# W_ih in one transfer per tile, the first gi on chip, and a copy moved to block 2, in a GRU with routed experts

## The chip, the cores and the metric

One core of a Trainium2 chip runs the whole program. The metric is the device time of one execution in microseconds, the median of several runs.

## The reference, cut to what matters

A GRU runs over T = 1024 steps for B = 4 sequences with D = 1024 features; each of its outputs goes through a router that picks two of eight experts (low rank, 128), and the result is added to x.

```
def cell(h, x):
    gi = x @ W_ih + b_ih
    gh = h @ W_hh + b_hh
    i_r, i_z, i_n = split(gi, 3); h_r, h_z, h_n = split(gh, 3)
    r = sigmoid(i_r + h_r); z = sigmoid(i_z + h_z)
    n = tanh(i_n + r * h_n)
    h_new = (1 - z) * n + z * h
    return h_new, h_new
hs = scan(cell, cond_2048, x over time)
# router: softmax(hs / |hs| @ router_w), top 2, renormalized to combine
out = x + sum over e of combine[:, e] * (hs @ Wa[e] @ Wb[e])
```

All is float32. W_ih and W_hh are 1024 x 3072, 12.6 MB each; x is 16.8 MB.

## The kernel before

The steps can't be run side by side, since each needs the h of the one before. What can be done ahead is gi, and the kernel does it in blocks of TB = 64 steps: while the steps of block n run on TensorE, the gi of block n + 1 is computed between them (`project` for block 1, `project_products` from block 2 on) and written to a scratch in HBM, from which `load_gi` brings it back in chunks of CH = 4 steps, two chunks ahead. DVE and ACT do a step's gates, POOL keeps the lists of the experts, SP issues nearly all transfers. Each engine has its own program, and semaphores order them; a semaphore wait holds everything behind it on that engine.

Block 0's gi has no steps to stand between, so it is computed up front, and W_hh is prepared at the same time. That stage is what the change rewrites:

- `load_x(blk)` on SP brings one block of x (64 steps, 4 sequences, 1 MB) into `x_raw` in 16 transfers: for each of NQ = 4 feature groups j and each sequence b, 32 partitions with 2 pieces of 1 KB. DVE transposes it chunk by chunk into `x_t` (`transpose_x`, counted by `xt_ready`).
- `load_wide(i)` on SP brings W_ih tile i of 24 as four transfers (one for each j, 32 partitions of 2 pieces of 2 KB). A tile is four columns of 128 by two chunks of 128 rows; c counts chunks, NC = 8. There are WR = 3 buffers `wide`, and tile i + 3 is loaded when TensorE has done tile i (`gi_done`).
- `project_wide(i)` on TensorE multiplies tile i with `x_t` into four banks of PSUM (`first_banks`), 256 columns each. When four tiles have gone by, four columns are whole.
- `evict_first` on ACT adds the bias and writes the four columns to `first_stage` (in `wb_x`, the tile called expert_b in the profile); SP stores them with one transfer of 512 KB into `gi_dram` (gi_scratch). TensorE's next four columns wait for `gi_read`.
- W_hh comes on POOL's queue in 32 pieces of 384 KB (128 partitions of 3 KB). ACT and DVE split each into three bf16 parts (`w_high`, `w_rest_ready`, `w_middle`, `w_low`); the evictions stand between the pieces in ACT's program, after every fifth or sixth one.
- POOL then clears the expert lists (`lists`, from a blank in the tile gi). SP, once all columns are stored (`first_out`) and the lists are clear, issues `load_gi(0, 0)` and `load_gi(0, 1)`, and behind them eight copies of Wa into another layout (`wa_dram`, 512 KB each, HBM to HBM) and one copy of x rows, which the experts need from block 6 on (`wa_out`).

Then the steps begin: TensorE goes on when W_hh is ready (`w_low`), and DVE's sum of gh and gi in the first step of a chunk waits for that chunk's `gi_in`. From block 2 on `load_half` brings 256 KB of W_ih at a time for `project_products`, three buffers in turn; x of block n + 2 is loaded at step X_LOAD = 56 of block n by the same `load_x`.

Of the kernel before, what the change touches and what calls it, by code (L numbers as in the profile page):

```python
# [102 lines left out]
def recurrence(nc, x, h_start, w_ih, w_hh, b_ih, b_hh, router_w, w_a, w_b, out, gi_dram, route):  # L103
# [26 lines left out]
    WR = 3  # L130
    WL = 2
    XDMA = DMA * NQ * B
# [14 lines left out]
    with ExitStack() as ctx:  # L147
# [25 lines left out]
        w_i = [proj[:, (2 + s) * 2 * HT:(3 + s) * 2 * HT].rearrange("p (c n) -> p c n", n=P) for s in range(WR)]  # L173
# [8 lines left out]

        wide = [proj[:, (2 + s) * 2 * HT:(3 + s) * 2 * HT].rearrange("p (c n) -> p c n", c=2) for s in range(WR)]
        first_stage = [wb_x[:, s * COLS:(s + 1) * COLS] for s in range(4)]
# [87 lines left out]
        first_banks = [ps_i[0], ps_i[1], ps_r, ps_y]  # L272
# [11 lines left out]
        cleared = sem("cleared")  # L284
# [4 lines left out]
        w_i_in = [sem(f"w_ih_in{s}") for s in range(WR)]  # L289
# [125 lines left out]
        def _(sp):  # L415
            def load_x(blk):
                for j in range(NQ):
                    for b in range(B):
                        src = x[b, bass.ds(blk * TB, TB), j * GW:(j + 1) * GW]
                        sp.dma_start(x_raw[j * Q:(j + 1) * Q, b, :, :],  # L420
                                     src.rearrange("(q i) f -> i q f", i=Q)).then_inc(x_in, DMA)
# [105 lines left out]
            for m in range(WR):  # L527
                load_wide(m)
# [28 lines left out]
            for e in range(E):  # L557
                sp.dma_start(wa_dram[e * P:(e + 1) * P, :].rearrange("p (c r) -> p c r", r=P),
                             w_a[e, :, :].rearrange("(c p) r -> p c r", p=P)).then_inc(wa_out, DMA)
            sp.dma_start(h_lists[DUMMY:DUMMY + P, :], x[0, 0:P, :]).then_inc(wa_out, DMA)  # L560
# [105 lines left out]
        def _(pool):  # L666
# [15 lines left out]

            for n in range(PIECES):
# [5 lines left out]

            blank = gi_all[:, :, :].rearrange("p s f -> p (s f)")[:, 0:ROWS // P * REC]\  # L690
                .rearrange("p (r w) -> p r w", w=REC)
            link(nc.gpsimd.iota(blank.bitcast(I32), [[0, ROWS // P], [0, REC]], base=FAR, channel_multiplier=0))
            link(nc.gpsimd.memset(blank[:, :, 1:2], 0.0))
            pool.dma_start(lists.rearrange("(p r) w -> p (r w)", p=P), blank.rearrange("p r w -> p (r w)"))\
                .then_inc(lists_clear, DMA)
# [924 lines left out]
```

## Time and profile before

| what | us |
|---|---|
| median of 3 runs | 9643.99 (9634.99 to 9645.88) |
| the profiled execution | 9650.36 |
| its span | 9648.6 |
| TensorE busy in it | 9574.9 (99%) |
| first matmul of W_ih | 20.15 |
| first matmul of the steps | 140.43 |
| matmul of the next step | 156.06 |

The profile is one execution on the chip. The span runs from its first instruction to its last; PE is TensorE's matmuls, PEld its weight loads, SPq the transfers that SP issues, DMA a transfer that something waits for. A busy time is the sum over an engine's instructions. In a timeline a row joins instructions of one kind; its duration runs from the first start to the last end, and matmuls overlap, so the next row starts before the end of the one above. A time to landing runs from the issue to the last byte.

### The profile page before, as it was taken

To read this page: it belongs to the slowest core of one execution; us is meant where nothing else is said; L and a number is where in the kernel's file an instruction comes from. 1 tells how busy PE (TensorE), PEld (TensorE's weight loads), DVE (VectorE), ACT (ScalarE), POOL (GpSimd) and SP (SyncE) were. 2 spreads that over 40 slices of the span, in tenths; PEclk is the share of its full clock that TensorE was granted. 3 is DMA by queue.
4 is the path that set the end of the run, shared out by engine and by line. 5 is a ranking of instruction groups with operands and counts; after the bars stand their busy time and mean duration, and the time that the engine had idled before them with its cause. 6 is when DMAs were issued, how large, how long until landed. Compare 5 with 4: busy or idle time off the path is not lost.

```text
span 9648.6 us, 543874 instructions
## 1 busy us (share of the span) xinstructions
PE 9574.9 (99%) x246424; PEld 7573.1 (78%) x246424; DVE 5882.6 (61%) x30339; ACT 1209.9 (13%) x4955; POOL 491.5 (5%) x1142
## 2 busy tenths in 40 slices
PE   7999999999999999999999999999999999999999
PEld 4568887888787888878888878888788778888676
DVE  5666666666666666566666666656665566656664
ACT  2111111111111111111111111111111111111111
POOL 1000000000000000000000000000000000000100
PEclk9999999999999999999999999999999999999999
DMA  7232222222222223333333333333333333333343
GB/s 191 81 91 63 62 69 61 65 60 65 66 61 67 59 64 83 80 80 78 76 82 81 80 76 75 83 81 79 82 74 82 79 82 80 76 78 79 87 99 90
DMA packets 1208078, 759.53 MB, mean 79 GB/s; under 512 B 850224, under 2 KB 996144, under 8 KB 1205744
## 3 DMA queue, kind: packets, MB, share of 16 engines
q1 hardware_dynamic: 1181424, 646.76, 27.1%
q0 software_dynamic: 24336, 77.98, 3.6%
q8 instruction: 1930, 31.62, 1.4%
q14 instruction: 388, 3.18, 0.1%
HBM read 566.37 MB, written 184.88 MB: 78 GB/s over the span
## 4 chain that ended last, share of the span: by engine, by line
PE 97%; SPq 1%; DMA 1%; DVE 0%; issue 0%; ACT 0%; DVEq 0%
PE gh_ps L1360 82%; PE gi_ps L1429 11%; PE y_ps L1469 1%; PE y_ps L1482 1%; PE gi_ps L1382 1%; SPq L420 1%; PE route_ps L1442 1%; DMA projection<-in_L_cond_W_ih 1%; PE gi_ps L1400 0%; PE gh_ps L1560 0%; PE gi_ps L1469 0%; PE gi_ps L1482 0%; DMA projection<-w_ih_by_partition 0%; PE gi_ps L1546 0%; PE route_ps L1400 0%
## 5 line engine op out<-in xcount | busy, mean ns | idle before, releaser
L1360 PE MATMUL gh_ps<-w_hh_parts,h_parts 128*12 128x288 bf16 (+1 forms) x196608 | 8424.2, 326 | 11.2 <-DVE h_parts L1010 7.5
L1360 PEld LDWEIGHTS gh_ps<-w_hh_parts,h_parts 128*12 128x12 bf16 x196608 | 6097.0, 88 | 1719.3 <-issue 91.0
L959 DVE STREAM_TRANSPOSE gh<-gh_ps 128x288 f32<-128x288 f32 (+1 forms) x2048 | 1197.1, 585 | 2156.4 <-PE gh_ps L1360 2117.2
L1429 PE MATMUL gi_ps<-projection 128*32 128x128 f32 x37632 | 1411.1, 273 | 3.4 <-DMA projection<-w_ih_by_partition 3.3
L1429 PEld LDWEIGHTS gi_ps<-projection 128*32 128x32 f32 x37632 | 1209.4, 110 | 190.2 <-DMA projection<-w_ih_by_partition 4.9
L1276 ACT ACTIVATE gate<-pre 128x24 f32<-128x24 f32 (+1 forms) x2048 | 473.5, 231 | 6963.0 <-DVE pre L972 6963.0
L965 DVE TENSOR_REDUCE gh_sum<-gh 128x36 f32<-128x108 f32 (+1 forms) x2048 | 652.6, 319 | 71.1
L980 DVE TENSOR_TENSOR h_cand<-h_cand,gate 128x12 f32<-128x12 f32 (+1 forms) x2048 | 361.2, 176 | 436.7 <-ACT gate L1276 436.2
L1279 ACT ACTIVATE cand<-h_cand 128x12 f32<-128x12 f32 (+1 forms) x2048 | 445.4, 217 | 932.7 <-DVE h_cand L983 932.7
L992 DVE TENSOR_TENSOR zn<-one_minus_z,cand 128x12 f32<-128x12 f32 (+1 forms) x2048 | 360.1, 176 | 249.6 <-ACT cand L1279 7.2
L1005 DVE TENSOR_TENSOR h_parts<-shared,h_parts 128x12 bf16<-128x12 f32 (+1 forms) x2048 | 359.9, 176 | 217.9 <-DVE shared L1000 6.7
L972 DVE TENSOR_TENSOR pre<-gh_sum,gi 128x24 f32<-128x24 f32 (+1 forms) x2048 | 393.5, 192 | 97.0 <-DMA gi<-gi_scratch 7.6
L998 DVE TENSOR_TENSOR h_parts<-zn,zh 128x12 bf16<-128x12 f32 (+1 forms) x2048 | 358.8, 175 | 73.6 <-DVE zn L992 0.2
L1010 DVE TENSOR_TENSOR h_parts<-h_rest,h_parts 128x12 bf16<-128x12 f32 (+1 forms) x2048 | 359.1, 175 | 72.7 <-DVE h_rest L1007 3.3
L983 DVE TENSOR_TENSOR h_cand<-h_cand,gi 128x12 f32<-128x12 f32 (+1 forms) x2048 | 359.1, 175 | 71.9
L1007 DVE TENSOR_TENSOR h_rest<-shared,h_parts 128x12 f32<-128x12 f32 (+1 forms) x2048 | 347.1, 170 | 2.8 <-issue 2.8
L974 DVE TENSOR_TENSOR h_cand<-gh_sum,b_hh_candidate 128x12 f32<-128x12 f32 (+1 forms) x2048 | 346.6, 169 | 0.2 <-issue 0.2
L987 DVE TENSOR_TENSOR zh<-gate,shared 128x12 f32<-128x12 f32 (+1 forms) x2048 | 345.6, 169 | 0.0
L1000 DVE TENSOR_TENSOR shared<-zn,zh 128x12 f32<-128x12 f32 (+1 forms) x2048 | 345.4, 169 | 0.0
L985 DVE TENSOR_SCALAR one_minus_z<-gate 128x12 f32<-128x12 f32 (+1 forms) x2048 | 344.4, 168 | 0.0
L834 POOL DMA_INDIRECT out<-shared,small x56 | 89.3, 1594 | 3561.5 <-ACT shared L1302 3098.1
L732 POOL TENSOR_SCALAR small<-small 128x1 f32<-128x1 f32 x33 | 7.8, 235 | 3621.8 <-DVE taken L1039 3328.1
(167 smaller groups left out, 2474.7 us busy)
## 6 DMA issues: line engine op xcount, KB each, us to landing
projection<-w_ih_sums SPq DMA_DIRECT2D x672, 256.0 KB, 3.1
projection<-w_ih_by_partition SPq DMA_DIRECT2D x504, 256.0 KB, 2.8
gi<-gi_scratch SPq DMA_DIRECT2D x256, 192.0 KB
gi_scratch<-gi_stage SPq DMA_DIRECT2D x360, 128.0 KB, 2.4
shared<-wa_by_partition SPq DMA_DIRECT2D x58, 512.0 KB, 4.7
expert_b<-in_L_ffn_Wb SPq DMA_DIRECT2D x58, 512.0 KB
x_raw<-expert_rows_of_h SPq DMA_DIRECT2D x228, 128.0 KB
projection<-in_L_cond_W_ih SPq DMA_DIRECT2D x192, 128.0 KB, 3.6
```

Of the source, the lines that this page charges most:

```text
L959: nc.vector.transpose(gh[k][:, :, :, :], ps[k][sp_][:, 0:GATES * n * Q].rearrange("p (q c i) -> p q c i", q=GATES, i=Q))\
L965: nc.vector.tensor_reduce(gh_sum[k][:, :, :, :].rearrange("p q c b -> p (q c) b"), gh[k][:, :, :, 0:SPLIT * B].rearrange("p q c (s b) -> p ...
L972: nc.vector.tensor_tensor(pre[k][:, :, :, :], gh_sum[k][:, 0:2, :, :], x_gates, ALU.add)\
L980: nc.vector.tensor_tensor(r_cand[k][:, :, :], h_cand[k][:, :, :], gate[k][:, 0, :, :], ALU.mult)\
L983: nc.vector.tensor_tensor(cand_in[k][:, :, :], r_cand[k][:, :, :], x_cand, ALU.add)\
L992: nc.vector.tensor_tensor(zn[k][:, :, :], omz[k][:, :, :], cand[k][:, :, :], ALU.mult)\
L1005: nc.vector.tensor_tensor(h_parts[:, sp_, c0:c1, 1, :], ring[now][:, c0:c1, :], h_parts[:, sp_, c0:c1, 0, :], ALU.subtract).then_inc(chain, 1)
L1010: nc.vector.tensor_tensor(h_parts[:, sp_, c0:c1, 2, :], h_rest[k][:, :, :], h_parts[:, sp_, c0:c1, 1, :], ALU.subtract).then_inc(parts_rea ...
L1276: nc.scalar.activation(gate[k][:, :, :, :], pre[k][:, :, :, :], ACT.Sigmoid)\
L1279: nc.scalar.activation(cand[k][:, :, :], cand_in[k][:, :, :], ACT.Tanh)\
L1360: ins = nc.tensor.matmul(ps[k_out][t % 2][j * Q:j * Q + SPLIT * B, 0:GATES * (o1 - o0) * Q], h_parts[:, (t - 1) % 2, c, :, :].rearrange("p ...
L1429: ins = nc.tensor.matmul(ps_i[(pair + BANK[s]) % 2][j * Q:(j + 1) * Q, 0:COLS // 2], w_half[q % WH][:, c, j * Q:(j + 1) * Q], x_of[what][: ...
```

## The change

It does four things.

1. A W_ih tile is now eight columns by one chunk: 128 partitions with 4 KB each, in a single transfer. There are WIDE = 2 buffers instead of 3. Eight columns are gathered in four banks, two columns in a bank, and the groups of eight change between two sets of four banks; the second set is `ps`, which the steps use later. Its four memsets on DVE go, and TensorE waits for that group's evictions before the steps instead.
2. x comes in 8 transfers of 128 KB for a block, one for each sequence and half, over 128 partitions; this `load_x` serves all 16 blocks.
3. ACT evicts eight columns at three places, after the pieces 10, 21 and 32 of W_hh, into two tiles of four columns (`first_rows`), and copies from there the gi of the first 8 steps into the tile gi (`turn_first`), so that `load_gi(0, 0)` and `load_gi(0, 1)` fall away. The lists' blank lies in that tile, so POOL clears the lists ahead of W_hh.
4. The copies of Wa and of the x rows go to block 2, one at every fourth step (`copy_a`).

```diff
 def load_x(blk):
-    for j in range(NQ):
-        for b in range(B):
-            src = x[b, bass.ds(blk * TB, TB), j * GW:(j + 1) * GW]
-            sp.dma_start(x_raw[j * Q:(j + 1) * Q, b, :, :],
-                         src.rearrange("(q i) f -> i q f", i=Q)).then_inc(x_in, DMA)
+    for b in range(B):
+        for q in range(TQ):
+            src = x[b, bass.ds(blk * TB + q * Q, Q), :]
+            sp.dma_start(x_raw[:, b, q, :], src.rearrange("i (j f) -> j i f", j=NQ)).then_inc(x_in, DMA)
...
 def load_wide(i):
-    g, c = i // 4, i % 4 * 2 * Q
-    for j in range(NQ):
-        sp.dma_start(wide[i % WR][j * Q:(j + 1) * Q, :, :],
-                     w_ih[j * GW + c:j * GW + c + 2 * Q, g * 4 * P:(g + 1) * 4 * P]
-                     .rearrange("(c i) n -> i c n", i=Q)).then_inc(w_i_in[i % WR], DMA)
+    g, c = i // NC, i % NC
+    sp.dma_start(wide[i % WIDE], w_ih[:, g * GC * P:(g + 1) * GC * P]
+                 .rearrange("(j c i) n -> c j i n", j=NQ, i=Q)[c, :, :, :]).then_inc(wide_in[i % WIDE], DMA)
+
+def store_first(h):
+    sp.wait_ge(gi_read, 4 * (h + 1))
+    sp.dma_start(gi_dram[:, 4 * h:4 * (h + 1), :].rearrange("p m t -> p (m t)"), first_rows[h % 2])\
+      .then_inc(first_out, DMA)
...
 for m in range(NM):
     sp.wait_ge(gi_done, m + 1)
-    if m + WR < NM:
-        load_wide(m + WR)
+    if m + WIDE < NM:
+        load_wide(m + WIDE)
...
-    if m == 0:
+    if m == NC // 2:
         sp.wait_ge(xt_ready, NC)
         load_x(1)
-    if m % 4 == 3:
-        sp.wait_ge(gi_read, m + 1)
-        sp.dma_start(gi_dram[:, m - 3:m + 1, :].rearrange("p m t -> p (m t)"), wb_x[:, :])\
-          .then_inc(first_out, DMA)
+    if m % NC == 1 and m > NC:
+        for h in range(2):
+            store_first(m // NC * 2 - 2 + h)
+for h in range(2):
+    store_first(NM // 4 - 2 + h)
 sp.wait_ge(first_out, DMA * NM // 4)
-sp.wait_ge(lists_clear, DMA)
-for k in range(2):
-    load_gi(0, k)
...
+    if n == 2 and t % 4 == 2 and t < 4 * (E + 1):
+        copy_a(t // 4)
...
-for k in range(2):
-    for s in range(2):
-        nc.vector.memset(ps[k][s][:, :], 0.0).then_inc(cleared, 1)
...
+def turn_first(h):
+    if h == 0:
+        act.wait_ge(lists_clear, DMA)
+    act.wait_ge(gi_read, 4 * (h + 1))
+    here = first_rows[h % 2].rearrange("p (c t b) -> p c t b", c=4, b=B)
+    for s in range(2):
+        nc.scalar.activation(gi[s][:, h // 2, h % 2 * 4:h % 2 * 4 + 4, :, :],
+                             here[:, :, s * CH:(s + 1) * CH, :], ACT.Copy).then_inc(first_turned, 1)
...
-    for m in range(n * NM // (PIECES + 1), (n + 1) * NM // (PIECES + 1)):
-        if m % 4 == 3:
-            act.wait_ge(gi_done, m + 1)
-            if m > 3:
-                act.wait_ge(first_out, DMA * (m // 4))
-            for k in range(m - 3, m + 1):
-                evict_first(k)
+    for g in range(GATES):
+        if n == PIECES * (g + 1) // GATES:
+            for h in (2 * g, 2 * g + 1):
+                if g:
+                    act.wait_ge(first_out, DMA * 2 * g)
+                    act.wait_ge(first_turned, 4 * g)
+                for k in range(4 * h, 4 * (h + 1)):
+                    evict_first(k)
+                turn_first(h)
+act.wait_ge(first_turned, 2 * NM // 4)
+for s in range(2):
+    act.sem_inc(gi_in[s], DMA)
...
-pe.wait_ge(cleared, 4)
+pe.wait_ge(gi_read, 2 * GC)
```

How the programs of the engines read at the start. On SP, at the very start, before (the numbers behind a transfer are partitions or rows by pieces by elements of the destination, x a count of issues):

```order
L420 DMA x_raw<-in_x 32x2x256 x16
L434 DMA projection<-in_L_cond_W_ih 32x2x512 x12
L532 DMA gh<-in_cond 4x4x32 [waits rows_cleared]
L532 DMA gh<-in_cond 4x4x32 x7
L535 DMA router<-in_L_ffn_router_w 128x8x8
```

On SP at the same place now, up to the first two stores:

```order
L424 DMA x_raw<-in_x 128x1x256 x8
L436 DMA projection<-in_L_cond_W_ih 128x1x1024 x2
L539 DMA gh<-in_cond 4x4x32 [waits rows_cleared]
L539 DMA gh<-in_cond 4x4x32 x7
L542 DMA router<-in_L_ffn_router_w 128x8x8
L436 DMA projection<-in_L_cond_W_ih 128x1x1024 [waits gi_done] x5
L424 DMA x_raw<-in_x 128x1x256 [waits xt_ready]
L424 DMA x_raw<-in_x 128x1x256 x7
L436 DMA projection<-in_L_cond_W_ih 128x1x1024 [waits gi_done] x5
L442 DMA gi_scratch<-expert_b 128x1024 [waits gi_bank_read]
L442 DMA gi_scratch<-projection 128x1024 [waits gi_bank_read]
```

Sixteen and twelve issues have become eight and two, block 1's x stands behind the fifth W_ih reload, and the first stores stand behind the reload of tile 11.

On ACT, before, from the sixth piece of W_hh on (w_hh_parts are the bf16 parts, expert_b the staged columns):

```order
L1259 ACTIVATE w_hh_parts<-shared 128x768 [waits w_hh_in1]
L1262 ACTIVATE w_hh_parts<-shared 128x768 [waits w_rest_ready]
L1232 ACTIVATE expert_b<-gi_ps,gi_bias 128x256 [waits gi_done]
L1232 ACTIVATE expert_b<-gi_ps,gi_bias 128x256
L1232 ACTIVATE expert_b<-route_ps,gi_bias 128x256
L1232 ACTIVATE expert_b<-y_ps,gi_bias 128x256
```

On ACT now, at the eleventh piece, where the first eight columns are evicted:

```order
L1283 ACTIVATE w_hh_parts<-shared 128x768 [waits w_hh_in2]
L1286 ACTIVATE w_hh_parts<-shared 128x768 [waits w_rest_ready]
L1246 ACTIVATE expert_b<-gi_ps,gi_bias 128x256 [waits first_columns_done] x4
L1256 ACTIVATE gi<-expert_b 128x64 [waits gi_bank_read,lists_clear]
L1256 ACTIVATE gi<-expert_b 128x64
L1246 ACTIVATE projection<-route_ps,gi_bias 128x256 [waits first_columns_done] x2
L1246 ACTIVATE projection<-y_ps,gi_bias 128x256 [waits gi_done] x2
L1256 ACTIVATE gi<-projection 128x64 [waits gi_bank_read]
L1256 ACTIVATE gi<-projection 128x64
```

The evictions moved from every fifth or sixth piece to every eleventh, and each four of them are followed by two copies into gi.

## Rows read from the trace of the kernel before

**Rows 1.** The page: the chain that ended last, by engine.

```profile
PE 97%; SPq 1%; DMA 1%; DVE 0%; issue 0%; ACT 0%; DVEq 0%
```

**Rows 2.** Busy us by stretch: PE, PEld, DVE, ACT, POOL; granted clock, DMA share, GB/s.

```profile
140.00:160.00 20.00, 15.11 (x340) 9.90 (x336) 7.81 (x34) 3.75 (x9) 0.00 (x0) 0.86 0.81 179
160.00:180.00 20.00, 20.00 (x461) 11.26 (x456) 13.34 (x62) 2.16 (x9) 0.00 (x0) 0.97 0.68 213
```

**Rows 3.** Waits, 0 to 165 us: waiter <- releaser, total, times, longest.

```profile
ACT expert_b L1232 <- PE y_ps L1400: 46.5, 6, 12.4
PE gi_ps L1400 <- DMA projection<-in_L_cond_W_ih: 45.6, 10, 20.2
...
DVE pre L972 <- DMA gi<-gi_scratch: 7.6, 1, 7.6
...
PE gh_ps L1360 <- DVE h_parts L1010: 4.9, 1, 4.9
```

**Rows 4.** TensorE's timeline, 0 to 165 us: start, duration, what, idle before.

```profile
20.15 3.64 PE L1400 MATMUL gi_ps<-projection 128*32 128x256 f32 x32 [20.15 <-DMA projection<-in_L_cond_W_ih]
...
66.88 1.94 PE L1400 MATMUL gi_ps<-projection 128*32 128x256 f32 x32
...
70.34 1.94 PE L1400 MATMUL gi_ps<-projection 128*32 128x256 f32 x32
...
140.43 7.98 PE L1360 MATMUL gh_ps<-w_hh_parts,h_parts 128*12 128x288 bf16 x192
...
156.06 5.61 PE L1360 MATMUL gh_ps<-w_hh_parts,h_parts 128*12 128x288 bf16 x72 [4.89 <-DVE h_parts L1010]
```

**Rows 5.** DMA, 49 to 52 us: all packets, then by queue (q0 POOL's, q1 SP's).

```profile
DMA packets 291, 1.25 MB, mean 416 GB/s; under 512 B 51, under 2 KB 51, under 8 KB 291
...
q0 software_dynamic: 180, 0.92, 74.2%
q1 hardware_dynamic: 111, 0.33, 28.2%
```

**Rows 6.** DMA, 41 to 44 us.

```profile
DMA packets 470, 0.74 MB, mean 247 GB/s; under 512 B 94, under 2 KB 122, under 8 KB 470
...
q1 hardware_dynamic: 470, 0.74, 106.8%
```

**Rows 7.** DMA issues, 14 to 20 us: count, KB each, median us to landing.

```profile
gh<-in_cond SPq DMA_DIRECT2D x8, 2.0 KB
router<-in_L_ffn_router_w SPq DMA_DIRECT2D x1, 32.0 KB, 9.2
```

**Rows 8.** SP's issues in its timeline, 0 to 165 us.

```profile
0.80 7.45 SPq L420 DMA_DIRECT2D x_raw<-in_x  x16
...
44.42 0.42 SPq L551 DMA_DIRECT2D gi_scratch<-expert_b  x1
...
151.62 12.96 SPq L558 DMA_DIRECT2D wa_by_partition<-in_L_ffn_Wa  x8
```

**Rows 9.** SP's issues around step 56 of block 1.

```profile
1244.84 10.33 SPq L420 DMA_DIRECT2D x_raw<-in_x  x16
1255.22 0.43 SPq L464 DMA_DIRECT2D projection<-w_ih_by_partition  x1
...
1259.80 0.32 SPq L464 DMA_DIRECT2D projection<-w_ih_by_partition  x1
```

**Rows 10.** Line 1429, the products of block 2 on: its idle time, times.

```profile
  DMA projection<-w_ih_by_partition: 8.2, 11
```

**Rows 11.** The page's groups: ACT's gates (busy, mean ns, idle before).

```profile
L1276 ACT ACTIVATE gate<-pre 128x24 f32<-128x24 f32 (+1 forms) x2048 | 473.5, 231 | 6963.0 <-DVE pre L972 6963.0
```

**Rows 12.** POOL's timeline where it clears the lists.

```profile
121.27 1.48 POOL L692 IOTA gi<- 128x530 int32 x1
...
123.44 0.60 POOL L694 DMA_DIRECT2D expert_lists<-gi  x1 [0.30 <-POOL gi L693]
```

More of the change, by code:

```diff
@@ L129, in recurrence @@
     VOPS = 10
-    WR = 3
     WL = 2
-    XDMA = DMA * NQ * B
+    XDMA = DMA * TQ * B
+    WIDE = 2
+    GC = 2 * NQ
     HALF = 512
@@ L181, in recurrence @@
         partial = sb("gi_partial", [P, COLS // 2])
-        wide = [proj[:, (2 + s) * 2 * HT:(3 + s) * 2 * HT].rearrange("p (c n) -> p c n", c=2) for s in range(WR)]
-        first_stage = [wb_x[:, s * COLS:(s + 1) * COLS] for s in range(4)]
+        wide = [proj[:, (3 + s) * FB:(4 + s) * FB] for s in range(WIDE)]
+        first_rows = [wb_x[:, :], proj[:, 2 * FB:3 * FB]]
+        first_stage = [rows_[:, s * COLS:(s + 1) * COLS] for rows_ in first_rows for s in range(4)]
         stage = [sb(f"gi_stage{s}", [P, COLS]) for s in range(2)]
@@ L271, in recurrence @@
         banks = [ps_y, ps_i[1]]
-        first_banks = [ps_i[0], ps_i[1], ps_r, ps_y]
+        first_banks = [[ps_i[0], ps_i[1], ps_r, ps_y], [ps[k][s] for k in range(2) for s in range(2)]]
         z_banks = [ps_i[0], ps_i[1], ps_y, ps_r]
@@ L288, in recurrence @@
         xt_ready = sem("xt_ready")
-        w_i_in = [sem(f"w_ih_in{s}") for s in range(WR)]
+        wide_in = [sem(f"w_ih_rows_in{s}") for s in range(WIDE)]
+        w_i_in = [sem(f"w_ih_in{s}") for s in range(WL)]
         w_half_in = [sem(f"w_half_in{s}") for s in range(WH)]
@@ L526, in _ @@
             load_x(0)
-            for m in range(WR):
+            for m in range(WIDE):
                 load_wide(m)
@@ L681, in link @@
                 pool.wait_ge(work, links[0])
-            for n in range(PIECES):
-                if n >= RAW:
-                    pool.wait_ge(w_high, n - RAW + 1)
-                    pool.wait_ge(w_rest_ready, n - RAW + 1)
-                pool.dma_start(w_raw[n % RAW], piece(w_hh, n)).then_inc(w_in[n % RAW], DMA)
             blank = gi_all[:, :, :].rearrange("p s f -> p (s f)")[:, 0:ROWS // P * REC]\
@@ L695, in _ @@
                 .then_inc(lists_clear, DMA)
+            for n in range(PIECES):
+                if n >= RAW:
+                    pool.wait_ge(w_high, n - RAW + 1)
+                    pool.wait_ge(w_rest_ready, n - RAW + 1)
+                pool.dma_start(w_raw[n % RAW], piece(w_hh, n)).then_inc(w_in[n % RAW], DMA)
             def count_up(tile, pattern, base, step):
@@ L1073, in add_w @@
                     for s in range(2):
-                        dve.wait_ge(w_i_in[s], (NM // WR + pair + 1) * (DMA * NQ))
+                        dve.wait_ge(w_i_in[s], (pair + 1) * (DMA * NQ))
+                    if pair == 0:
+                        dve.wait_ge(first_out, DMA * NM // 4)
                     dve.wait_ge(w_sum_out, pair * 4 * DMA)
@@ L1389, in project_wide @@
             def project_wide(i):
-                g, c0 = i // 4, i % 4 * 2
-                pe.wait_ge(w_i_in[i % WR], (i // WR + 1) * (DMA * NQ))
+                g, c = i // NC, i % NC
+                pe.wait_ge(wide_in[i % WIDE], (i // WIDE + 1) * DMA)
                 if g == 0:
-                    pe.wait_ge(xt_ready, c0 + 2)
-                for k in range(4):
-                    if c0 == 0 and g:
-                        pe.wait_ge(gi_read, (g - 1) * 4 + k + 1)
-                    for c in range(2):
-                        for j in range(NQ):
-                            ins = nc.tensor.matmul(
-                                first_banks[k][j * Q:(j + 1) * Q, 0:COLS],
-                                wide[i % WR][:, c, k * P + j * Q:k * P + (j + 1) * Q],
-                                x_t[:, c0 + c, :, :].rearrange("p t b -> p (t b)"),
-                                start=(c0 + c == 0), stop=(c0 + c == NC - 1))
+                    pe.wait_ge(xt_ready, c + 1)
+                for k in range(GC):
+                    if c == 0 and g > 1:
+                        pe.wait_ge(gi_read, (g - 2) * GC + k // 2 * 2 + 2)
+                    for j in range(NQ):
+                        ins = nc.tensor.matmul(
+                            first_banks[g % 2][k // 2][j * Q:(j + 1) * Q, k % 2 * COLS:(k % 2 + 1) * COLS],
+                            wide[i % WIDE][:, k * P + j * Q:k * P + (j + 1) * Q],
+                            x_t[:, c, :, :].rearrange("p t b -> p (t b)"),
+                            start=(c == 0 and k % 2 == 0), stop=(c == NC - 1), skip_group_check=True)
+                    if c == NC - 1 and k in range(1, GC - 1, 2):
+                        ins.then_inc(first_done, 1)
                 ins.then_inc(gi_done, 1)
```

32 lines of the change are left out of this document (18 added, 14 removed).

## The prediction

> **What bounds the kernel now.** First the chain on the page: 97% of it is TensorE's work [rows 1]. So only time in which TensorE waits, or work taken from it, can move the end. Then the table of stretches: from 160 us on TensorE is busy in full, and its idle time lies before that [rows 2]. That is the part which the change rewrites; the 1024 steps behind it are one row of matmuls nearly without a gap, and whatever moves the moment at which the steps begin moves the end by as much. The waits of the first 165 us say what ends that idle time: TensorE waits 45.6 us for W_ih tiles and 4.9 us for h_parts in step 0, which DVE makes late because its first sum waits 7.6 us for gi; ACT is held 46.5 us by TensorE's columns, which costs nothing as long as W_hh is ready in time [rows 3]. TensorE's own timeline gives the work. A tile of W_ih takes 3.46 us from start to start (66.88 to 70.34); 24 tiles begin at 20.15, and step 0 follows the last at 140.43. Behind step 0's matmuls the 4.89 us stand before the row at 156.06 [rows 4]. The point to move is therefore 140.4 + 4.9 = 145.3 us: a kernel whose steps start at T without that second wait ends T - 145.3 later than this one.
>
> **The transfers that TensorE waits for.** Two stretches show how fast the 16 DMA engines are. From 49 to 52 us they are full (74.2 + 28.2%), mostly with W_hh, which fills 128 partitions a transfer, and move 416 GB/s, 26 each [rows 5]. From 41 to 44 us they are just as full with W_ih and x alone, 32 partitions a transfer, and move 247 GB/s, 15.4 each [rows 6]. So the shape of a transfer decides its pace, and W_ih in its old shape is poor.
>
> **The new shape.** The change puts a tile of 512 KB into one transfer: 128 partitions, 4 KB in one piece each. Taken as a wide transfer like W_hh's, that is 512 KB at 416 GB/s = 1.3 us, and W_ih would stop being a bound. But the source is not a plain 128 rows: it is 4 groups (j) of 32 rows (i), with 256 rows from group to group, and 4 is its outermost count; x's new transfers are the same, 4 by 32 by 256. Every large transfer of the kernel before has 16, 32, 64, 128 or 1024 outermost on both sides. If the work is dealt out to the engines by the outermost counts of the two sides, 4 against 128, four engines carry the whole of W_ih and of x, and twelve look on. The trace has one group with 4 outermost on both sides, gh<-in_cond (4x4x32): 2 KB a transfer, too small for a pace. It is given no time to landing, where the router's load issued right behind it has one, 9.2 us [rows 7]. That is a hint that it was dealt out otherwise, no more.
>
> The Trainium skill, "DMA: Bandwidth & Descriptors", section "Why a DMA increments its semaphore by 16 and not by 1", states that a transfer runs on the largest number of engines, up to 16, that divides the slowest count of both its sides as the instruction carries them; here that is 4. By that rule the sum is the slow one below, and by the pace of W_hh's shape alone it is the first rival. No row here shows the rule for a large transfer.
>
> I take four engines as likeliest: a group is the outermost thing in the pattern, and no row shows a large transfer spread wider than its outermost counts allow.
>
> **The sum on those four engines.** They carry a sixteenth of W_hh like all others, and all of W_ih and x. One of them moves between 26 GB/s (the uncrowded stretch) and 15.4 GB/s (the crowded one). I take 18, nearer to the crowded stretch: there, too, several engines fill a small set of partitions in the same order at the same time, and the four shares of a tile start together and run down their 32 partitions in step.
> - W_ih: 24 tiles, 524 KB / (4 x 18 GB/s) = 7.3 us each, 175 us (121 at 26; 204 at 15.4). TensorE's 3.46 us and the reissue, 0.42 us by the store of the same size [rows 8], hide beside the other buffer's transfer.
> - x of blocks 0 and 1, 1.05 MB each: 14.6 us each, 29 in all (20; 34).
> - W_hh: 32 transfers of 384 KB; a sixteenth of 12.6 MB is 0.79 MB, at 26 GB/s 30 us.
> - gi stores, four of the six before the last tile: 4 x 524 KB / 16 at 26 GB/s = 5 us; the list clearing, moved ahead of W_hh on POOL's queue, 265 KB / 16: 0.7 us.
> - the first transfer's start 2 us (first issue at 0.80 [rows 8]); landing of the last tile 1 us, its matmuls 3.5 us.
>
> Sum: 2 + 29 + 175 + 30 + 5.7 + 4.5 = 246 us, against 145.3: **+101 us**. At 26 GB/s it is 2 + 20 + 121 + 30 + 5.7 + 4.5 = 183, +38; at 15.4 it is 2 + 34 + 204 + 30 + 5.7 + 4.5 = 280, +135.
>
> **The same shape inside the blocks.** x for blocks 3 to 15 is loaded at step 56 of blocks 1 to 13, on the queue that also brings TensorE its half tiles. In block 1 the sixteen old issues run 10.33 us from 1244.84, the next half tile is issued at 1255.22, and TensorE is done with the buffer before it, and so comes to that half tile, at 1259.80, where SP reissues [rows 9]. Now there are eight issues, but on four engines the bytes, from about 1245.8 on, end 14.6 us later at 1260.4, the half tile lands some 1.1 us behind them, at 1261.5, and TensorE stands 1.7 us: x 13 blocks, **+23 us** (nothing at 26 GB/s, where it lands at 1256.9; 1263.9, 4.1 us and +54 in all at 15.4). What such a wait looks like is there already: 11 waits, 8.2 us in the whole trace [rows 10].
>
> **Edits that I cost at nothing, and their cover.** The second wait of step 0 goes, since ACT writes eight steps' gi on chip and no transfer stands before DVE's first sum; its 4.9 us are in the 145.3. ACT adds 12 copies of 128x64, about as long as its gates, 0.23 us each [rows 11], 2.8 us in the 46.5 that it waits now; the last two come behind the last tile, beside step 0's first matmuls, which run 7.98 us [rows 4]. Evictions stay 24; in groups of eight they hold W_hh's conversion longer at a time, in a stage that is 100 us longer, so W_hh is ready first. SP's waits for evictions have the next W_ih load queued behind them; the load for tile 11 is issued ahead of the first, and bounded by ACT's idle time the wait costs nothing. POOL's list clearing ahead of W_hh puts its first load back by what it takes from 121.27 on, 2.8 us [rows 12], against the same slack. The four memsets off DVE lay beside TensorE's wait. The experts' copy goes from SP's row at 151.62, 12.96 us for eight [rows 8], to block 2, one in every fourth step: an issue of 1.6 us and 1 MB of traffic ahead of a half tile that is issued 14 us before its use; with that cover gone it would cost 1.6 us x 9 = 14.
>
> **Rivals.**
> 1. *All sixteen engines carry the tile* (faster). For it: the transfer fills 128 partitions as W_hh's does, at 416 GB/s. Then W_ih and x land early, TensorE starts some 4 us sooner (eight issues of x where sixteen took 7.45 us), 24 x 3.46 = 83 us follow from 16 us on, and 2 to 10 us go to a granted clock below 1 (0.86 from 140 to 160 us [rows 2]) and to W_hh beside the two buffers: T = 101 to 109, -36 to -44 us, about 9604. Against it: the shape of the source.
> 2. *Sixteen engines, but two buffers for three.* A pair of tiles takes 3.46 + 0.42 + 1 for the start + 2.5 (half of 416 GB/s beside W_hh) + 1 for landing = 8.4 us, 4.2 a tile: T = 16 + 101 = 117, -28 us, 9616; where W_hh's bursts double the transfer's time it is 5.4 a tile, 147, no change. From 5.4 us a tile on, the third buffer's loss eats the gain.
> 3. *Four engines, in nobody's way* (slower, but little): the sum at 26 GB/s, +38 us, 9682, inside my range.
>
> **How the numbers follow.** Base is the median, 9643.99; the profiled execution took 9650.36 with a span of 9648.6, 6.4 us more, which belongs to both kernels and is left out. Forecast: 9644 + 101 + 23 = 9768 us. A measurement of this kernel tells 0.2%, 19 us, from no change. Chances: four engines 0.80, of it 0.01 within 0.2%; rival 1 0.11; rival 2 0.09, of it 0.04 within 0.2%. So faster 0.16, same 0.05, slower 0.79. Range: the forecast's ends, 9682 less some us of W_hh that hides in gaps, and 9644 + 135 + 54 = 9833 with 12 us for block 0's own loads behind x: 9675 to 9845. The faster fifth is left out.
>
> **What would show it.** Right: a W_ih tile's time to landing above 10 us (two are in the queue), the 16 engines' mean share well under a half for the first 200 us, TensorE waiting over 100 us for W_ih, a half tile late by some us behind each block's x, and no wait of DVE for gi in step 0. Wrong: landing in 2 to 4 us and a first step before 115 us, which is rival 1; landing near 5 us with TensorE waiting at every tile, rival 2. A step 0 that waits for gi or for W_hh would mean that a cover named above is not there.

## The result, and the profile after

| | before | changed |
|---|---|---|
| median, us | 9644.72 (the runs beside the changed kernel's) | 9738.74 (9734.29 to 9743.2, 4 runs) |
| span of the profiled execution | 9648.6 | 9738.8 |
| first matmul of W_ih | 20.15 [rows 4] | 28.49 |
| steps run from | 140.4 + 4.9 = 145.3 [rows 4] | 224.8 |
| half tiles late in the blocks, TensorE's wait | 3.3 | 14.9 |

The changed kernel is slower: ratio 1.0101 (95% interval 1.0089 to 1.0114), +94 us. The forecast was 9768, its range 9675 to 9845.

First the waits of TensorE, ACT and DVE up to 260 us (us in total, times, longest). They answer to [rows 3].

```profile
PE gi_ps L1423 <- DMA projection<-in_L_cond_W_ih: 86.2, 13, 28.5
ACT expert_b L1246 <- PE gi_ps L1423: 76.9, 3, 43.4
...
PE gh_ps L1423 <- DMA projection<-in_L_cond_W_ih: 27.1, 6, 7.9
...
DVE projection L905 <- DMA x_raw<-in_x: 22.1, 1, 22.1
```

TensorE now waits 86.2 + 27.1 = 113.3 us for W_ih tiles, where it waited 45.6. DVE's wait for gi and TensorE's wait for h_parts are gone: no idle time stands before step 1's row at 235.33. TensorE's timeline, first product, first step, second step (start, us, line, operation, count, idle before):

```profile
28.49 3.62 PE L1423 MATMUL gi_ps<-projection 128*32 128x256 f32 x32 [28.49 <-DMA projection<-in_L_cond_W_ih]
...
224.82 7.97 PE L1389 MATMUL gh_ps<-w_hh_parts,h_parts 128*12 128x288 bf16 x192
...
235.33 3.15 PE L1389 MATMUL gh_ps<-w_hh_parts,h_parts 128*12 128x288 bf16 x72
```

So the point that the prediction calls T moved from 145.3 to 224.8, +79.5 us. The stretches say what the DMA engines did meanwhile (from:to, length, busy of PE, PEld, DVE, ACT and POOL, TensorE's granted clock, mean busy share of the 16 DMA engines, GB/s):

```profile
60.00:80.00 20.00, 14.87 (x217) 7.89 (x212) 0.00 (x0) 0.00 (x0) 0.00 (x0) 0.85 0.23 83
80.00:100.00 20.00, 7.98 (x120) 3.94 (x115) 0.00 (x0) 3.65 (x11) 0.00 (x0) 0.74 0.23 89
...
200.00:220.00 20.00, 13.51 (x168) 6.61 (x172) 0.00 (x0) 0.00 (x0) 0.00 (x0) 0.68 0.21 77
```

In these stretches W_hh rests (DVE, which splits it, does nothing); in the last W_ih is alone, in the first two it has block 1's x beside it, in the new shape too. A share of 0.21 to 0.23 is 3.4 to 3.7 of 16 engines, at 23 to 24 GB/s each. The trace's packets agree: from 60 to 80 us SP's queue has four under way at once for 70% of the time and a fifth for 11%. So do its semaphore updates: each transfer of the two new shapes is followed by five (one soon after the issue, four when its data is in), as each of gh<-in_cond is, and each in the old shapes by 16. The last of a W_ih tile's five comes 8.1 to 21.9 us after its issue, 10.9 at the median.

The list of DMA issues up to 240 us (count, KB each, median us from issue to landing) gives no landing for the two new shapes, as it gave none for gh<-in_cond in [rows 7]; those in the old shapes have one. By itself a missing landing proves little: before the change w_ih_by_partition<-projection has none either, whose semaphore has 15.96 updates a transfer in the trace. Above the list are the two queues (packets, MB, share of the 16 engines' time):

```profile
q1 hardware_dynamic: 9792, 19.97, 23.8%
q0 software_dynamic: 2832, 12.88, 19.1%
...
projection<-in_L_cond_W_ih SPq DMA_DIRECT2D x24, 512.0 KB
x_raw<-in_x SPq DMA_DIRECT2D x16, 128.0 KB
```

The rest is inside the blocks. SP's issues around x's load, as in [rows 9], and behind them TensorE's row at the half tile that follows (two timelines):

```profile
1321.03 8.15 SPq L424 DMA_DIRECT2D x_raw<-in_x  x8
1329.22 1.25 SPq L471 DMA_DIRECT2D projection<-w_ih_by_partition  x1
```

```profile
1336.90 0.64 PE L1454 MATMUL gi_ps<-projection 128*32 128x128 f32 x16 [0.96 <-DMA projection<-w_ih_by_partition]
```

The half tile behind x is issued at 1329.22 and used at 1336.90, 7.7 us later, after 0.96 us of waiting; the median of such a transfer is 2.9 us. There are 13 such waits (TensorE's waits in the whole trace, of the kernel before and of the changed one; its weight loads and matmuls together have 33.3 us in 26 now, for the 8.2 in 11 of [rows 10], which so counts most waits twice):

```profile
PE gi_ps L1429 <- DMA projection<-w_ih_by_partition: 3.3, 5, 1.5
```

```profile
PE gi_ps L1454 <- DMA projection<-w_ih_by_partition: 14.9, 13, 1.7
```

That is +11.6 us. 79.5 + 11.6 = 91.1, and the two spans differ by 90.2, the medians by 94.0: nothing else of size is left.

### The profile page after: what moved, and what is told of

Read it like the earlier page. It is cut to its first block, busy times and chain, and to the rows that moved or that the text cites. A ratio compares the mean times of both kernels' runs of the same rounds, so it can differ in the third digit from the quotient of the medians.

```text
span 9738.8 us, 543682 instructions
## 1 busy us (share of the span) xinstructions
PE 9590.8 (98%) x246424; PEld 7544.0 (77%) x246424; DVE 5883.1 (60%) x30335; ACT 1206.5 (12%) x4967; POOL 491.4 (5%) x1142
## 4 chain that ended last, share of the span: by engine, by line
PE 95%; DMA 2%; SPq 1%; DVE 1%; issue 0%; ACT 0%; DVEq 0%
PE gh_ps L1389 80%; PE gi_ps L1454 10%; DMA projection<-in_L_cond_W_ih 1%; SPq L424 1%; DMA projection<-w_ih_by_partition 1%; PE y_ps L1494 1%; PE y_ps L1507 1%; PE gi_ps L1406 1%; PE route_ps L1467 1%; PE gh_ps L1585 0%; PE gi_ps L1423 0%; PE gh_ps L1423 0%; PE gi_ps L1494 0%; PE gi_ps L1507 0%; DVE gh L966 0%
## 5 line engine op out<-in xcount | busy, mean ns | idle before, releaser
L1454 PE MATMUL gi_ps<-projection 128*32 128x128 f32 x37632 | 1413.5, 273 | 15.6 <-DMA projection<-w_ih_by_partition 14.9
```

The lines of the kernel that those rows point to most:

```text
L1454: ins = nc.tensor.matmul(ps_i[(pair + BANK[s]) % 2][j * Q:(j + 1) * Q, 0:COLS // 2], w_half[q % WH][:, c, j * Q:(j + 1) * Q], x_of[what][: ...
```

## The experiments

The theory is that the new shapes run on four DMA engines. Its rivals are sixteen engines, and the two tile buffers. "T" is again the start of the steps, with the wait for h_parts behind step 0 added where there is one.

| kernel | W_ih tile | x | buffers | first product | T | median | ratio to before (95%) |
|---|---|---|---|---|---|---|---|
| changed | 4 groups | 4 groups | 2 | 28.5 | 224.8 | 9738.7 | 1.0101 (1.0089 to 1.0114) |
| w2_halves | 2 by 2 groups | 4 groups | 2 | 33.5 | 317.1 | 9833.1 | 1.0198 (1.0181 to 1.0215) |
| w16_rows | 4 x 32 rows | 4 groups | 2 | 27.4 | 172.7 | 9684.6 | 1.0044 (1.0027 to 1.0060) |
| x16_rows | 4 groups | 32 rows | 2 | 23.3 | 224.8 | 9723.0 | 1.0083 (1.0066 to 1.0100) |
| both16_rows | 4 x 32 rows | 32 rows | 2 | 15.8 | 153.8 | 9650.8 | 1.0010 (1.0001 to 1.0020) |
| both16_late_evict | 4 x 32 rows | 32 rows | 2 | 15.6 | 153.4 | 9654.2 | 1.0011 (1.0002 to 1.0020) |
| both16_gi_back | 4 x 32 rows | 32 rows | 2 | 15.2 | 157.9 | 9662.4 | 1.0019 (1.0010 to 1.0028) |
| both16_three | 4 x 32 rows | 32 rows | 3 | 16.4 | 141.7 | 9641.9 | 0.9997 (0.9988 to 1.0006) |
| after_three | 4 groups | 4 groups | 3 | 27.8 | 201.7 | 9717.1 | 1.0078 (1.0063 to 1.0094) |
| three_late | 4 x 32 rows | 32 rows | 3 | 15.8 | 135.8 | 9636.7 | 0.9994 (0.9985 to 1.0003) |
| natural_tiles | 128 rows | 32 rows | 2 | 27.3 | 148.8 | 9649.7 | 1.0006 (0.9997 to 1.0016) |
| natural_three | 128 rows | 32 rows | 3 | 20.7 | 125.1 | 9624.1 | 0.9982 (0.9973 to 0.9991) |
| before_x4 | as before | 4 groups | 3 | 27.8 | 163.5 | 9679.3 | 1.0036 (1.0024 to 1.0049) |

The medians of the kernel before beside these runs lay between 9641.6 and 9644.7.

In after_three, three_late and natural_three T leaves something out. With one row stage ACT's last evictions wait for a store, DVE's first sum waits 5 us for ACT, and TensorE stands another 1.9 to 2.2 us inside step 0 (natural_three, TensorE's timeline and a wait of DVE):

```profile
133.72 1.07 PE L1421 MATMUL gi_ps<-projection 128*32 128x256 f32 x16 [1.98 <-issue]
```

```profile
DVE pre L989 <- ACTq L1314: 5.0, 1, 5.0
```

By the start of the second step these three are 2.3 to 2.6 us later than T says.

### How many engines: w2_halves

The changed kernel with each tile in two transfers. The bytes are the same, but the outermost count of each is 2.

```diff
-sp.dma_start(wide[i % WIDE], w_ih[:, ...].rearrange("(j c i) n -> c j i n", j=NQ, i=Q)[c, :, :, :])
+for k in range(2):
+    sp.dma_start(wide[i % WIDE][k * 2 * Q:(k + 1) * 2 * Q, :],
+                 w_ih[:, ...].rearrange("(j c i) n -> c j i n", j=NQ, i=Q)[c, k * 2:(k + 1) * 2, :, :])
```

> The changed kernel, but each W_ih tile comes in two transfers of 64 partitions, whose source is 2 groups by 32 rows. Theory (a transfer is dealt out by its outermost counts): two engines carry all W_ih. Each then moves 24 x 64 packets of 4 KB, at the 0.178 us that they took on average in the changed kernel 273 us, with 26 us of x, 43 us of W_hh, 5 us of stores and 7 us around it the steps begin near 354 us, 129 later than the 224.8 of the changed kernel: about 9868 us. Rival (the engines are dealt out otherwise, and the loss comes from two buffers or the new order of work): the same bytes in smaller transfers, within 10 us of the changed kernel's 9739.

Measured: 9833.1, +94 us on the changed kernel, and T 317.1, +92.3. Two smaller transfers in place of a large one cost as much again as the whole change. A stretch of it in which W_ih is alone (columns as above):

```profile
200.00:220.00 20.00, 12.50 (x128) 5.52 (x128) 0.00 (x0) 0.00 (x0) 0.00 (x0) 0.66 0.13 53
```

0.13 of 16 is 2.1 engines, at 25 GB/s each. SP's queue has two packets under way for 95% of this stretch, and each W_ih transfer is followed by three semaphore updates, one early and two late. So the outermost count deals a transfer out, 2 to two engines and 4 to four. Sixteen engines are out, and so is the amount of bytes, which is the same in both kernels. The Trainium skill states the rule for it ("DMA: Bandwidth & Descriptors", "Why a DMA increments its semaphore by 16 and not by 1"); the traces agree with it for 2 and for 4, with shares of 0.13 and 0.23. The size was less than expected (9868, T 354): a packet of 4 KB took 163 ns on average and not the 178 of the changed kernel, which is 23 of the 37 us in T. The rest is open.

### Each transfer in the old manner: w16_rows, x16_rows, both16_rows

W_ih alone, x alone, and both, in transfers to 32 partitions each; all else stays as changed.

```diff
 # w16_rows and both16_rows, load_wide
-sp.dma_start(wide[i % WIDE], ...[c, :, :, :]).then_inc(wide_in[i % WIDE], DMA)
+for j in range(NQ):
+    row = j * GW + c * Q
+    sp.dma_start(wide[i % WIDE][j * Q:(j + 1) * Q, :],
+                 w_ih[row:row + Q, g * GC * P:(g + 1) * GC * P]).then_inc(wide_in[i % WIDE], DMA)
 # x16_rows and both16_rows: load_x as before the change
```

> The changed kernel, but each W_ih tile comes in four transfers of 32 partitions by 4 KB (outermost count 32 on both sides); x stays in its new shape. Theory: W_ih is off the four engines; x still is on them. First tile at 28.5 us as in the changed kernel, 24 x 3.46 = 83 us of matmuls, and one stall of some 12 us behind block 1's x: steps from about 125 to 135 us, about 9640 us with the 11.6 us of late half tiles inside the blocks kept. Rival (two buffers for three, or eight columns by one chunk, is the loss): steps still begin after 200 us, over 9710 us.

> The changed kernel, but x comes in the old 16 transfers of 32 partitions for a block; W_ih stays in its new shape. Theory: four engines lose 26 us of x before the steps, of which 7 come back as their share, and the half tiles inside the blocks are late by 3 us in all and not by 15: steps near 205 us, 9739 - 20 - 12 = 9707 us. Rival (x's shape costs nothing in the blocks, its few late half tiles being there before too): about 9719 us, with the waits of the half tiles still near 15 us.

> The changed kernel with both in transfers of 32 partitions: W_ih in four a tile, x in 16 a block; all else of the change stays (eight columns by one chunk, two buffers, first gi on chip, copies in block 2). Theory: the four engines are the whole loss. First tile near 18 us, 83 us of matmuls, some 10 us of waits while W_hh comes: steps from 110 to 120 us, 25 to 35 us ahead of the kernel before, 9610 to 9620 us. Rival (two buffers for three eat the gain): 5.4 us a tile, steps near 148 us, 9645 us or more.

Measured: 9684.6, 9723.0 and 9650.8. The two shapes together are 88 of the 94 us. But no expectation held as written; of the rivals the one of both16_rows did (two buffers, 9645 or more). Two things were missing from them.

One is x. w16_rows and both16_rows differ in x's shape alone, and by 33.8 us: 18.9 in T, and in the blocks 13.7 (15.0 us of half tiles that come late, against 1.3). In x16_rows, where W_ih keeps four engines, the old x gives only the blocks' part, 15.8 us; T stays at 224.8, though the first product is 5.2 us earlier. Its two queues up to 240 us, to set beside those of the changed kernel above, show the same bytes taking more of the engines' time, (27.5 - 23.8 + 20.3 - 19.1)% of 16 x 240 us = 188 us:

```profile
q1 hardware_dynamic: 10240, 19.98, 27.5%
q0 software_dynamic: 2832, 12.88, 20.3%
```

By the size of the packets 87 us of it are x's own, of 1 KB, and the rest mostly W_ih's and W_hh's: x in 32 partitions slows what runs beside it. That this alone ate the 5 us, and the 20 that x should have left to W_ih on the four engines, no run shows.

The other is that both16_rows does not gain. Sixteen engines bring its tiles, the first product is 4.3 us earlier than before the change, and still T is 153.8, 8.5 later than 145.3. Its waits up to 260 us:

```profile
PE gi_ps L1426 <- DMA projection<-in_L_cond_W_ih: 42.6, 9, 15.8
ACT expert_b L1249 <- PE gi_ps L1426: 38.0, 3, 23.4
...
PE gh_ps L1426 <- DMA projection<-in_L_cond_W_ih: 12.0, 5, 5.9
```

Two causes offer themselves: ACT, which stands 23.4 us before TensorE's group while W_hh rests, and the third buffer, which is gone.

### Which of the two: both16_late_evict and both16_three

```diff
 # both16_late_evict: ACT turns to the groups after pieces 20, 32, 32
-if n == PIECES * (g + 1) // GATES:
+if n == (20, 32, 32)[g]:
 # both16_three: a third buffer in place of the second row stage; SP's stores move with it
-WIDE = 2
+WIDE = 3
-wide = [proj[:, (3 + s) * FB:(4 + s) * FB] for s in range(WIDE)]
-first_rows = [wb_x[:, :], proj[:, 2 * FB:3 * FB]]
+wide = [proj[:, (2 + s) * FB:(3 + s) * FB] for s in range(WIDE)]
+first_rows = [wb_x[:, :], wb_x[:, :]]
...
-if g:
-    act.wait_ge(first_out, DMA * 2 * g)
-    act.wait_ge(first_turned, 4 * g)
+if h:
+    act.wait_ge(first_out, DMA * h)
+    act.wait_ge(first_turned, 2 * h)
```

> As both16_rows (start of the steps 153.8), but ScalarE turns to the first group's eviction after 20 of the 32 pieces of W_hh instead of 10, and to the second and third after all 32 instead of 21 and 32: it no longer stands before TensorE for 23.4 + 14.7 us while W_hh's stream rests. If that rest is what eats the gain, the streams of W_hh and W_ih overlap better and the steps start some 8 us earlier: 9641 to 9645. Rival, two buffers or crowding set the tiles' rate: no change, 9649 to 9653, or later because W_hh then takes its bandwidth from the first tiles.

> As both16_rows, but with three tile buffers as before the change; the second row stage that stood in the third buffer's place is gone, so the second half of each group's eviction waits for the first half's store. If the lost third buffer is what eats the gain, the waits of TensorE for tiles up front (54.6 us in both16_rows) shrink by 10 or more and the steps start at 140 to 146: 9637 to 9643. Rival, the rate is set by crowded transfers and by the rests of W_hh: 9648 to 9656.

Measured: 9654.2 with T 153.4, no change, although ACT's first wait for a group fell to 3.3 us; and 9641.9 with T 141.7. The third buffer gives 12.1 us in T, and the holding of ACT gives nothing. With two buffers the load of a tile starts only when TensorE has read the tile before last, so TensorE's own 3.46 us and the transfer's way follow on one another. In both16_three the last word is no longer W_ih's: its tiles were done at 132.5, and TensorE then waited for the last parts of W_hh, after ACT had stood 26.1 us for the stores of its one stage (TensorE's timeline, then a wait):

```profile
141.74 9.46 PE L1391 MATMUL gh_ps<-w_hh_parts,h_parts 128*12 128x288 bf16 x192 [9.28 <-DVE shared L949]
```

```profile
ACT expert_b L1248 <- DMA gi_scratch<-expert_b: 26.1, 3, 16.3
```

### Does the third buffer help four engines: after_three

The same edit on the changed kernel.

> The changed kernel as it is (each tile one transfer by four groups of 32 rows, x in the new shape), but with three tile buffers and one row stage, as both16_three has them. Theory: four DMA engines carry W_ih, x and their quarter of W_hh and are busy nearly all the time (DMA share 0.22 to 0.23 of sixteen in the stretches in which nothing else runs), so a third buffer only lengthens the queue in front of them: start of the steps 220 to 228 and 9733 to 9743 us, as the changed kernel. Rival: the chain of two buffers (TensorE reads, then the next load starts) sets the tile's rate as in both16_rows, where the third buffer gave 10 us; then 9715 to 9728.

Measured: 9717.1, and T 201.7, 23.1 earlier than 224.8. The theory of this expectation falls. The four engines weren't full, and the forecast's claim that start and reissue hide beside the other buffer was wrong. TensorE's timeline here has what the changed kernel's has not, a row of tiles in which nothing else stands in the way:

```profile
62.89 1.93 PE L1422 MATMUL gi_ps<-projection 128*32 128x256 f32 x32 [0.91 <-DMA projection<-in_L_cond_W_ih]
...
67.88 1.93 PE L1422 MATMUL gi_ps<-projection 128*32 128x256 f32 x32 [1.32 <-DMA projection<-in_L_cond_W_ih]
...
72.88 1.93 PE L1422 MATMUL gi_ps<-projection 128*32 128x256 f32 x32 [1.34 <-DMA projection<-in_L_cond_W_ih]
...
77.88 1.93 PE L1422 MATMUL gi_ps<-projection 128*32 128x256 f32 x32 [1.34 <-DMA projection<-in_L_cond_W_ih]
```

A tile each 5.0 us is 524 KB / 5.0 us = 105 GB/s, 26 GB/s for each of four engines. That is the uncrowded pace of [rows 5], not the 18 of the forecast. Both causes hold, then: four engines set 5.0 us a tile, and two buffers add 23 us (21 by the start of the second step).

With two buffers TensorE's own time stands in the chain, and there it is often more than 3.46 us. Two tiles of the changed kernel, one behind a wait and one behind none:

```profile
200.77 3.64 PE L1423 MATMUL gi_ps<-projection 128*32 128x256 f32 x32 [4.08 <-DMA projection<-in_L_cond_W_ih]
...
206.83 1.90 PE L1423 MATMUL gi_ps<-projection 128*32 128x256 f32 x32
```

The first takes 6.06 us to the start of the second, and the granted clock from 200 to 220 us is 0.68, a mean between its two levels of 1.2 and 2.4 GHz; the second takes 3.63. How much of the 23 us this is, no run separates.

### The gi on chip by itself: both16_gi_back

```diff
+sp.wait_ge(first_turned, 2 * NM // 4)
+for k in range(2):
+    load_gi(0, k)
...
-for s in range(2):
-    act.sem_inc(gi_in[s], DMA)
```

> As both16_rows, but the first 8 steps' gi is loaded back from DRAM before the steps, as before the change; what ScalarE copies on chip is overwritten by it. The trace of before shows 4.9 us of TensorE waiting in step 0 for this, and the loads stand behind the last stores and their landing: expected 5 to 9 us over both16_rows, 9656 to 9660. Rival, the loads hide behind step 0: 9650 to 9652.

Measured: 9662.4, a little over the expectation, and ratio 1.0019 where both16_rows had 1.0010. The wait behind step 0 is back in TensorE's timeline:

```profile
168.62 4.96 PE L1393 MATMUL gh_ps<-w_hh_parts,h_parts 128*12 128x288 bf16 x72 [7.26 <-DVE h_parts L1023]
```

The intervals of the two ratios meet (to 1.0020, from 1.0010), so the time alone doesn't separate them; the wait of 7.26 us does. T is only 4.1 us later than in both16_rows, since step 0 starts 3.2 us earlier here. This part of the change is worth some 4 to 7 us.

### x's new shape by itself: before_x4

The kernel before with the changed `load_x`, and nothing else.

> The kernel before with x alone in the changed kernel's shape (8 transfers of 4 groups by 32 rows a block instead of 16 to 32 partitions each). Between w16_rows and both16_rows, which differ in x's shape alone, the first product came 11.5 us later (27.35 against 15.84), the steps 18.9 us later, and half tiles kept TensorE waiting 15.0 us against 1.3 inside the blocks: together 33.9 us. If that is a property of x's transfers (four engines, and whatever stands behind them in SyncE's queue), it is here too: 12 to 15 us in the blocks and 8 to 19 us before the steps, 9662 to 9676 us. Rival, three buffers and the later W_ih take up what comes late up front, and only the blocks' share is left: 9653 to 9657.

Measured: 9679.3, +35.5 us, a little over the expectation. T is 158.9 + 4.6 = 163.5, +18.2, and half tiles wait 13.8 us against 3.3, +10.5: 28.7, with the spans 29.1 apart. What x does up front is a first product 7.6 us later and, most of all, one wait of TensorE, while W_ih's transfers stand behind block 1's x:

```profile
69.24 3.64 PE L1399 MATMUL gi_ps<-projection 128*32 128x256 f32 x32 [23.58 <-DMA projection<-in_L_cond_W_ih]
```

### A tile on sixteen engines: natural_tiles, three_late, natural_three

If the source were 128 plain rows, one transfer would carry the tile on all engines. It can be: the order of the features is free as long as x has the same. So natural_tiles reads 128 rows in a row, and loads x of block 0 in that order (32 transfers, in pieces of 128 bytes).

```diff
 # natural_tiles
+sp.dma_start(wide[i % WIDE], w_ih[c * P:(c + 1) * P, g * GC * P:(g + 1) * GC * P])
 # x of block 0, for each half q, sequence b and group j
+src = x[b, q * Q:(q + 1) * Q, :].rearrange("i (c j f) -> j i c f", j=NQ, f=Q)
+sp.dma_start(x_raw[j * Q:(j + 1) * Q, b, q, :].rearrange("i (c f) -> i c f", f=Q), src[j, :, :, :])
```

> W_ih up front in one transfer of 128 whole rows by 4 KB for each tile (x of the first block is loaded in the order that fits, in transfers to 32 partitions each; x of later blocks in the shape of before). Both the landing partitions and the source rows are then 128 in a row, so if the number of engines is set by the outermost counts and only transfers to 32 partitions crowd each other, a tile runs on all sixteen engines uncrowded: W_ih 12.6 MB and W_hh 12.6 MB at the 411 GB/s of rows 5 take 61 us, TensorE's 24 tiles of 3.45 us take 83 us at full clock and become the bound behind the first tile at 20 us: steps start at 105 to 120 instead of 145.3, and the kernel takes 9605 to 9625 us. Rival: two buffers and the group evictions that hold the scalar engine cost what they cost with 32-row transfers, whatever the tile's shape: 9640 to 9655.

Measured: 9649.7. The rival was right. (The pace in [rows 5] is 416 GB/s, not 411.) The tile lands in 4.9 us, where the changed kernel has no time to show, but with two buffers, and with SP busy for 22 us with x first, T is 148.8:

```profile
0.81 22.37 SPq L433 DMA_DIRECT2D x_raw<-in_x  x32
```

```profile
projection<-in_L_cond_W_ih SPq DMA_DIRECT2D x24, 512.0 KB, 4.9
```

The next two take the third buffer and move ACT's evictions behind W_hh's pieces; natural_three also has half of x's transfers issued by ACT.

```diff
 # three_late and natural_three
+for h in range(2 * GATES):
+    if n == (20, 24, 32, 32, 32, 32)[h]:
 # natural_three: on ACT's queue, for each b and j
+act.dma_start(x_raw[j * Q:(j + 1) * Q, b, 1, :].rearrange("i (c f) -> i c f", f=Q), src[j, :, :, :])
```

> both16_three, with ScalarE's evictions moved to after 20 and 24 of the 32 pieces of W_hh (first group) and after all 32 (the rest). In both16_three W_ih was through at 132.4 and the steps waited to 141.7 for W_hh's parts, while ScalarE had stood 26 us for the stores of its one row stage. If that wait is what is left, W_hh is ready before W_ih and the steps start at 128 to 135: 9627 to 9636. Rival, the DMA engines are full (share 0.91 up to 140 us) and W_ih is pushed back by what W_hh gains: 140 to 145, 9640 to 9646.

> three_late with W_ih up front as in natural_tiles (one transfer of 128 rows by 4 KB for each tile, x of block 0 in the order that fits), and half of x's 32 transfers issued by ScalarE beside SyncE's half, so that the first tile isn't kept back to 27 us. If in natural_tiles only the two buffers and the late start hid what a tile on sixteen uncrowded engines gives (from the first product to the steps 121.5 us, against 138.0 in both16_rows), the first product is at 16 to 20 and the steps start at 110 to 125: 9608 to 9626. Rival, W_hh's chain of pieces or the full DMA engines set the end: as three_late, 128 to 135, 9627 to 9636.

Measured: three_late 9636.7, T 135.8, just past its range, W_hh no longer last; its ratio can't be told from that of both16_three. natural_three 9624.1, inside its range, ratio 0.9982 (0.9973 to 0.9991): faster than both kernels, 18 us under the one before. Its steps (TensorE's timeline):

```profile
123.76 7.98 PE L1404 MATMUL gh_ps<-w_hh_parts,h_parts 128*12 128x288 bf16 x192
...
137.99 3.10 PE L1404 MATMUL gh_ps<-w_hh_parts,h_parts 128*12 128x288 bf16 x72 [1.34 <-DVE h_parts L1027]
```

T is 125.1, 20.2 before 145.3. Between three_late and natural_three lie 10.7 us of T, though the second's first product comes 4.9 us later. The two differ in the tile's transfer and in how block 0's x comes; since that x delays the first product, the gain behind it is put down to the tile in one transfer of 128 rows. No run changes the tile alone.

## Why the prediction was right, and where its sizes were off

**Right: what bounds, and what follows from T.** All kernels above end by their T and their late half tiles: the changed one 79.5 + 11.6 for 90.2 in the spans, natural_three -20.2 for -17.8 in the medians. The medians stray from it by up to 8 us; the profiled execution of before, from which 145.3 comes, took 6.4 us more than its median.

**Right: four engines.** Shares of 0.23 with four groups and 0.13 with two, four and two packets at once, and five and three semaphore updates a transfer; gh<-in_cond, at which [rows 7] had hinted, has five before the change already. Of the signs, a landing above 10 us (10.9 at the median), over 100 us of waiting for W_ih (113.3) and no wait for gi are there; the mean DMA share of the first 200 us was 0.45, under a half but not well under.

**Off: the pace of one engine.** This is the term that was furthest off. I took 18 GB/s, near the crowded stretch [rows 6], because the shares would run down their partitions in step. They don't crowd: after_three shows 26. So W_ih is 24 x 5.0 = 120 us, not 175. x's packets of 1 KB took 46 ns at the median, 22 GB/s an engine: 24 us, not 29.

**Off: two buffers at nothing.** "Hide beside the other buffer's transfer" was weighed only under sixteen engines, as rival 2. It costs 23.1 us here and 12.1 in both16_rows. The changed kernel's 24 tiles go from 28.49 to 224.82, 8.2 us each: 5.0 us on the engines, and the rest from the wait for a buffer, from x and from W_hh. The forecast's 7.3 for a tile is near it by another sum.

**Off: W_hh.** I took 30 us of each engine, and 0.7 for the lists; q0's share is 19.1% of 240 us, 46 us for both and the small biases; the trace of before had 29.4% of 165 us, 48.5, to read. This is the mean of all sixteen engines. What the four spent on W_hh beside W_ih is not shown.

With these terms the sum is 2 + 24 + 120 + 46 + 5 + 4.5 = 201.5, for after_three's 201.7; the changed kernel's 224.8 is that and the two buffers' 23.1, which were read from these same two kernels. That it closes so well is partly luck, by the mean taken for W_hh. The forecast's 246 was 21 us too long up front, and it came so near by luck too: 60 too much for W_ih and x, 15 too little for W_hh and 23 too little for the buffers nearly cancel.

**Half right: inside the blocks.** x does push a half tile back in every one of 13 blocks, but by 11.6 us in all, not 23 (13 x 1.7 is 22). The path was right: in block 1 x's last semaphore update comes 15.2 us after its first issue, where the forecast had 15.6, and TensorE, which comes to the half tile 14.9 us after that issue, stands 1.0 us and not 1.7. So here x moved at 18 GB/s an engine, the pace that failed for W_ih, and the low end of the range, by which 26 GB/s lands the half tile before its use, was wrong. before_x4 shows 10.5 us from x alone.

**Edits costed at nothing.** The wait behind step 0 is gone, as said, worth 4 to 7 us (both16_gi_back). With two buffers, moving the evictions changed T by 0.4 us (both16_late_evict); with three and one row stage they hold W_hh, and moving them gave 5.9 (three_late against both16_three). ACT's copies and POOL's lists were not tried by themselves. Nor was the experts' copy in block 2, but two traces tell its cost: from SP's load of x in block 1, at 1244.84 [rows 9], to the one in block 2 the kernel before takes 577.57 us; both16_rows, which has the nine copies between and x in the old shape, takes 577.36 (before, then both16_rows):

```profile
1822.41 12.42 SPq L420 DMA_DIRECT2D x_raw<-in_x  x16
```

```profile
1250.30 9.95 SPq L424 DMA_DIRECT2D x_raw<-in_x  x16
...
1827.66 11.35 SPq L424 DMA_DIRECT2D x_raw<-in_x  x16
```

So the cover held, and the 14 us without it did not come.

**The rivals.** Sixteen engines (rival 1) is refuted. Rival 2 was right about the buffers, though not about this kernel: both16_rows and natural_tiles have sixteen engines and two buffers, and they end within 0.1% of no change, as its last sentence said. Rival 3, four engines at 26 GB/s, had W_ih's pace right and 57 us too little, of which the buffers, W_hh, x and the blocks are 23 + 15 + 4 + 11.6.

## What to carry to other kernels

Before merging transfers, look at the outermost count of both sides as the pattern carries it: 4 groups of 32 rows ran on four engines, a quarter of the machine, and a plain 128 rows, reached by reordering features, on all. A DMA share that stays near 4 or 2 sixteenths while TensorE waits, and a transfer without a time to landing in the profile, are together what this looks like. When a transfer is made larger, count the buffers too: the third one was worth 12 to 23 us of T, and the better shape showed only in natural_three, with that buffer, later evictions and x issued on two queues.

## What the hardware showed unexpectedly

- Few engines are not slow engines: four moved 26 GB/s each into 128 partitions in pieces of 4 KB (5.0 us a tile), two 25 each, while sixteen on transfers to 32 partitions had moved 15.4 each [rows 6].
- With x in transfers to 32 partitions the engines are busy longer than with x on four of them: 188 us more over all sixteen in 240 us, for the same bytes (x16_rows).
- The cost of x on few engines falls on what is queued behind it: 23.58 us in one wait up front, and half tiles of 256 KB, one of which was used 7.7 us after its issue where the median transfer takes 2.9, though their own shape had not changed.
